# Moving half B's DMA transposes, down weights and attention steps in a fused attention and feed-forward kernel

### What does this kernel compute?

```python
x = x + _L0_attn_ref(_layernorm(x, axis=-1), Wq, Wk, Wv, Wo, bo, lq1, lq2, lk1, lk2)
x = x + _L0_ffn_ref(_layernorm(x, axis=-1), w_gate, w_up, w_down)

# attention: over the heads of one token, not over tokens
att = jnp.einsum('bnqd,bnkd->bnqk', q, k)          # 32 x 32 for each token
att = softmax(att)
diff = att[:, :, :H, :H] - lam * att[:, :, H:, H:]
out = jnp.einsum('bnah,bhnd->bnad', diff, v)
out = out * rsqrt(mean(out * out) + EPS) * (1.0 - LAM_INIT)
return out.reshape(b, n, DIM) @ Wo.T + bo

# feed-forward
h = silu(x @ w_gate) * (x @ w_up)
h_sparse = _sparsify_2to4(h)                       # keeps the 2 largest of each 4
return h_sparse @ w_down
```

### What was edited?

Three things move. The transposes of blocks 4 to 7 stand at other places in the SyncE queue: one goes ahead of the first weight tile `w` whose tile `w - 8` is last read at block 21, 25, 33 or 43 or later (by the old rule 9, 16, 28 and 44). The norm pieces of blocks 6 and 7 and the loads of their input move with them. In the pairs, the weights of the pair two after down pairs 1 and 2 of each quarter are issued ahead of these pairs' staging loads. Steps 9 to 15 of the attention start at other blocks, the parts of B's steps have other offsets (and two of A's parts too), and the second norm's last chunks are spread in another way.

```diff
--- before.py
+++ after.py
@@ -53,7 +53,7 @@
 NB = len(BLOCKS)
 
 AT_O, AT_G = AT["o", 0, 0], AT["g", 0, 0]
-BASE = ([AT["q", 1, 0] + 2 + 4 * u for u in range(8)] + [AT_O + o for o in (-1, 4, 10, 20, 27, 33, 41, 49)])
+BASE = ([AT["q", 1, 0] + 2 + 4 * u for u in range(8)] + [AT_O + o for o in (-1, 5, 11, 18, 26, 34, 43, 51)])
 KD_AT = [b - 5 for b in BASE]
 KD_AT[8] = AT["k", 1, 15] + 1
 V4_AT = [b - 1 for b in BASE]
@@ -64,12 +64,12 @@
 IN_SPLIT = [n + k for n, hf in DSPLIT.items() for k in range(1, TOGETHER[hf])]
 
 PART_NAMES = ("shift", "exp", "weights", "values0", "values1", "meansq0", "meansq1", "apply0", "apply1")
-STEP_AT = [(0, 0, 1, 4, 6, 5, 7, 5, 7)] * 8 + [(0, 1, 2, 5, 8, 6, 10, 7, 11), (0, 2, 3, 6, 9, 7, 11, 8, 12), (0, 2, 3, 6, 7, 7, 11, 9, 13), (0, 2, 4, 8, 10, 9, 11, 10, 14), (0, 1, 3, 5, 9, 7, 11, 8, 12), (0, 2, 3, 6, 9, 8, 11, 8, 12), (0, 2, 3, 6, 10, 7, 11, 6, 11), (0, 3, 3, 6, 8, 7, 11, 8, 12)]
+STEP_AT = [(0, 0, 1, 4, 6, 6, 7, 5, 6)] * 8 + [(0, 1, 1, 5, 7, 6, 9, 7, 11), (0, 2, 2, 5, 7, 6, 9, 7, 10), (0, 1, 2, 6, 8, 9, 12, 10, 12), (0, 3, 5, 8, 10, 10, 11, 11, 12), (0, 2, 4, 6, 9, 8, 11, 8, 12), (0, 2, 3, 6, 9, 8, 11, 9, 12), (0, 0, 2, 5, 6, 6, 9, 5, 9), (0, 2, 1, 4, 7, 5, 9, 7, 11)]
 
 STEPS_BEFORE_LN2 = (11, 16)
 
-LN2_CHUNKS = {0: {2: range(0, 16)}, 1: {2: range(0, 3), 3: range(3, 6), 4: range(6, 9), 5: range(9, 12),
-                                       6: range(12, 14), 7: range(14, 16)}}
+LN2_CHUNKS = {0: {2: range(0, 15), 6: range(15, 16)},
+              1: {2: range(0, 3), 3: range(3, 7), 4: range(7, 10), 5: range(10, 13), 7: range(13, 16)}}
 
 ACT_SUMS_AT = {AT["d", 1, 3 + 2 * k]: k for k in range(4)}
 FIRST_SUMS_AT = NB - 3
@@ -113,9 +113,10 @@
 
 FIRST_T_AT = {8 + k: k for k in range(4)}
 XRES_AT = (3, 6, 9, 12)
-LN1_PIECES = {4: (5, 5, 7, 7), 5: (12, 12, 14, 14), 6: (16, 20, 24, 26), 7: (30, 34, 38, 42)}
-LN1_RSTD = {4: 6, 5: 13, 6: 22, 7: 36}
-LN1_LOAD = {6: 8, 7: 17}
+LN1_PIECES = {4: (5, 5, 7, 7), 5: (12, 12, 14, 14), 6: (18, 22, 28, 30), 7: (32, 34, 38, 42)}
+LN1_RSTD = {4: 6, 5: 13, 6: 24, 7: 36}
+LN1_LOAD = {6: 14, 7: 20}
+TRANSPOSE_AFTER = {4: 21, 5: 25, 6: 33, 7: 43}
 K_STAGED = 12
 LAID_A = NCH + K_STAGED
 
@@ -164,7 +165,7 @@
 TILES = weight_tiles()
 VB_TILES = [w for w, (k, i, first, last) in enumerate(TILES) if k == "v" and BLOCKS[first][1] == 1 and i % 4 < 3]
 W0 = len(TILES)
-TRANSPOSE_AT = {b: next(w for w in range(8, W0) if TILES[w - 8][3] >= LN1_PIECES[b][3] + 2) for b in range(4, 8)}
+TRANSPOSE_AT = {b: next(w for w in range(8, W0) if TILES[w - 8][3] >= TRANSPOSE_AFTER[b]) for b in range(4, 8)}
 TILE_OF = {}
 for _w, (_k, _i, _first, _last) in enumerate(TILES):
     for _n in range(_first, _last + 1):
@@ -526,8 +527,13 @@
                     e.dma_start(stg[slot][:, :], acc_d[di % 8][:, 512 * (t % 4):512 * (t % 4 + 1)]
                                 ).then_inc(st_in[slot], 16)
 
+            def masks_before_stage(n):
+
+                return n >= 0 and PAIRS[n][0] == "d" and NTH[PAIRS[n]] % 8 in (1, 2)
+
             for n in range(NP):
-                stage_loads(n - 2)
+                if not masks_before_stage(n - 2):
+                    stage_loads(n - 2)
                 kind, q, x = PAIRS[n]
                 for k in range(2):
                     w = W0 + 2 * n + k
@@ -538,6 +544,8 @@
                     tile = 16 * q + (x + 8 * k if kind == "d" else 2 * x + k)
                     dst = p_weights(n, k)[:, :]
                     e.dma_start(dst, w_dram[kind][tile]).then_inc(w_in[w % NSLOT], 16)
+                if masks_before_stage(n - 2):
+                    stage_loads(n - 2)
             for n in (NP, NP + 1):
                 stage_loads(n - 2)
             for t in range(92, 96):
```

### What does the profiler show before the change?

The page is one execution under the profiler, slowest core; times in us unless marked ns, Lnnn a source line. Parts: engine busy times, 40 slices in busy tenths (PEclk is TensorE's granted clock), DMA queues, the critical chain, the costliest instruction groups (busy, mean ns, idle before and its releaser), DMA issues.

```text
span 1707.0 us, 28017 instructions; the slowest of 8 cores (1695.4 to 1707.0 us)
## 1 busy us (share of the span) xinstructions
PE 1675.6 (98%) x9262; PEld 805.9 (47%) x9262; DVE 1088.8 (64%) x1672; ACT 502.1 (29%) x776; POOL 204.3 (12%) x281
## 2 busy tenths in 40 slices
PE   6899999999999999999999999999999999999998
PEld 3388644444444444444444444444444444444443
DVE  4277566388675465335367778557777745787774
ACT  3155566523453111000122223122222211222211
POOL 1133444310100101001000000110000111000021
PEclk9999999999999999999999999999999999999999
DMA  9975778776756646445422226862223686222286
GB/s 297 167 240 180 207 239 255 230 241 204 257 172 235 197 152 198 156 150 191 166 99 74 99 75 194 241 231 85 89 93 106 184 245 213 75 99 74 87 256 225
DMA packets 96442, 297.76 MB, mean 174 GB/s; under 512 B 19888, under 2 KB 20144, under 8 KB 94384
## 3 DMA queue, kind: packets, MB, share of 16 engines
q1 hardware_dynamic: 79312, 236.20, 44.6%
q0 software_dynamic: 16992, 59.78, 10.6%
HBM read 247.71 MB, written 37.75 MB: 167 GB/s over the span
## 4 chain that ended last, share of the span: by engine, by line
PE 91%; DMA 3%; DVE 3%; issue 1%; ACT 1%; SPq 0%; DVEq 0%; POOL 0%; ACTq 0%; POOLq 0%
PE pd L770 29%; PE pd L822 17%; PE lg L822 14%; PE po L822 10%; PE pm L822 7%; PE pd L757 4%; PE pd L698 2%; PE lg L698 2%; DMA ws<-wd 1%; PE po L698 1%; PE pm L698 1%; DMA ws<-wq 1%; PE pd L786 1%; PE pd L640 1%; DVE tcb L1158 1%
## 5 line engine op out<-in xcount | busy, mean ns | idle before, releaser
L770 PE MATMUL pd<-act,ws 128*128 128x512 bf16 (+1 forms) x2048 | 451.5, 379 | 0.6 <-DVE act L1162 0.2
L770 PEld LDWEIGHTS pd<-act,ws 128*128 128x128 bf16 (+1 forms) x2048 | 198.6, 98 | 236.1 <-issue 1.2
L616 POOL DMA_DIRECT2D acc<-stg x64 | 34.6, 542 | 570.5 <-DVE stg L1352 502.5
L757 PE MATMUL pd<-ws,act 128*128 128x512 bf16 (+1 forms) x448 | 99.0, 379 | 1.4 <-ACT vtk L1006 1.4
L822 PE MATMUL po<-act,ws 128*128 128x512 f16 x384 | 90.7, 379 | 0.0
L822 PE MATMUL pm<-act,ws 128*128 128x512 f16 x384 | 90.7, 379 | 0.0
L822 PE MATMUL pd<-act,sw 128*128 128x512 f16 x384 | 90.7, 379 | 0.0
L822 PE MATMUL pd<-actt,ws 128*128 128x512 f16 x384 | 90.7, 379 | 0.0
L822 PE MATMUL lg<-actt,ws 128*128 128x512 f16 x384 | 90.7, 379 | 0.0
L770 PE MATMUL pd<-hid,ws 128*128 128x512 bf16 x384 | 83.7, 379 | 0.0
L1442 DVE TENSOR_TENSOR hid<-gs,pd 128x512 bf16<-128x512 f32 x32 | 21.8, 685 | 93.7 <-PE pd L770 93.6
(11 more groups left out here) (263 smaller groups left out, 2744.9 us busy)
## 6 DMA issues: line engine op xcount, KB each, us to landing
ws<-wg SPq DMA_DIRECT2D x80, 512.0 KB, 3.9
ws<-wu SPq DMA_DIRECT2D x80, 512.0 KB, 4.1
ws<-wd SPq DMA_DIRECT2D x80, 512.0 KB, 5.3
ws<-wv SPq DMA_DIRECT2D x48, 512.0 KB, 5.7
stg<-acc SPq DMA_DIRECT2D x96, 256.0 KB, 7.1
ws<-wq SPq DMA_DIRECT2D x32, 512.0 KB, 6.2
ws<-wk SPq DMA_DIRECT2D x32, 512.0 KB, 5.0
ws<-wo SPq DMA_DIRECT2D x32, 512.0 KB, 5.5
```

The costliest lines, as they stand in the source:

```text
L616: e.dma_start(dst, stg[STG_SLOT[t]][:, :]).then_inc(st_out[STG_SLOT[t]], 16)
L757: ins = e.matmul(bank[:, :], lhs[:, tok:tok + 128], rhs[:, 512 * (c % 4):512 * (c % 4 + 1)], start=(c == 0), stop=(c == NCH - 1))
L770: ins = e.matmul(bank[:, :], lhs[:, 128 * c:128 * (c + 1)], rhs, start=(c == 0), stop=(c == NCH - 1))
```

### What were the times without the change?

| what | value |
| --- | --- |
| time, median of 3 runs | 1706.96 us (1705.32 to 1708.83) |
| time of the profiled execution | 1708.36 us |
| its span, slowest core (6) | 1707.0 us |
| TensorE busy | 1675.6 us, 98% of the span |
| VectorE busy | 1088.8 us, 64% |
| ScalarE busy | 502.1 us, 29% |
| GpSimd busy | 204.3 us, 12% |
| chain that ended last | TensorE 91%, DMA 3%, VectorE 3% |
| core 6, TensorE busy 80 to 84 us, 84 to 90 us | 0.00 us, 4.87 us |
| core 6, granted clock 84 to 90 us | 0.51 |
| core 6, TensorE busy 540 to 560 us | 17.76 us |
| longest wait of TensorE on core 6, at the start | 11.3 us, for VectorE's first norms |
| TensorE waiting for B's first keys, core 6 | 1.1 us |
| two pairs of queries of A, core 6 (100.52 to 113.12 us) | 12.6 us |

### Faster or slower?

Run time stayed within half a per cent, down by 0.34%.

The changed kernel took 1701.3 us (median of 13 runs), the kernel before 1708.71 us beside it: a ratio of 0.9966, 95% interval 0.9954 to 0.9978. So it is 0.34% faster, some 6 us. The forecast of 1698 us had the direction right and was 3.3 us too low.

A forecast was written before the change was run, and what follows sets the result against it. TensorE, busy 98% of the span, bounds the kernel. Core 6 loses 6.3 + 3 of 1707.0 us, core 4 some 8 of 1704.1, both reaching 1695 to 1697; with 1.4 above span this gives 1698 us, range 1694 to 1703.5.

The forecast's parts named there:

- Only idle time and clock can be won, since TensorE is 98% busy: Whole kernel: TensorE is busy 98% of the span, so only its idle time or time at the lower clock can be won.
- The slowest core sets the time; query weights behind a transpose of 18.7 us cost it 6.3 us and 3 us of clock: First query pair, core 6: half B's first transpose holds SyncE 18.72 us; TensorE idles 6.34 us, half clock about 3 more.
- Down weights behind staging cost up to 3.2 us: Near the end, core 4: 3.2 us of stall on down weights queued behind staging that waits for masks; the change removes it.
- The attention places have little to win: Attention steps, moved one to three blocks: TensorE waits only about 1 us there, for half B's first keys.
- And a little to lose: Same attention stretch: moving the steps may also cost a little; no size was given.
- All cores come to the undisturbed span: Whole kernel: cores 6 and 4, at 1707.0 and 1704.1 us, both come to the undisturbed 1695 to 1697 us.
- A transpose among the pairs may hold the queue as long as the first did and stall a pair: Query pairs: 18.72 us hold plus 4.5 us landing against 18.9 of cover, at two of four transposes: 1713 us; slower 0.04.

### Why was the prediction right in its direction and 3.3 us too low?

The main cause of the measured 0.34%: the same work is done, but stalls of TensorE of 2 to 6 us on late DMA transfers, most of them followed by a slower clock, are gone but for one: four of the eight cores had them in the profiled execution before, one has one after. The chip waits for the slowest of eight, and that one fell from 1705.8 to 1699.7 us in the median, while the quickest stayed (1695.8 and 1696.0). There were three such stalls before, at the first query weights, at half B's first keys and at the down weights near the end, and by the medians each part that was put back by itself was missed: with the attention places put back it kept a ratio of 0.9977, with the down weights put back 0.9992, with half B's attention places alone put back 0.9975, against 0.9966. The transposes were not put back by themselves; what they do is read from the run that moved them alone. Only the down weights stand clear of the noise by this measure: the interval of the whole change is 0.9954 to 0.9978, that without the attention places 0.9967 to 0.9986, that without half B's 0.9964 to 0.9986, that without the down weights 0.998 to 1.0004. That the attention places carry part of the gain rests on the medians of the slowest core (1702.9 and 1702.2 us against 1699.7) and on the waits.

- **Only idle time and clock can be won, since TensorE is 98% busy.** Right. Busy times of the engines and bytes moved are the same before and after.
- **The slowest core sets the time; query weights behind a transpose of 18.7 us cost it 6.3 us and 3 us of clock.** Right in what the stall costs and that the order can take it away: with the transposes alone moved no core waited for these weights, and the ratio was 0.9986 (interval 0.9971 to 1.0001). The reason given is incomplete. The length of the hold does not decide: before, the first transpose held the queue for 12.0 to 13.2 us on four cores that did not wait, and for 7.2 us on one that waited 2.2 us though its weights were issued 4.8 us after the transpose had left the queue. What the three waiting cores share is that the weights took 13.9 to 17.0 us to land, behind a transpose that itself took 23.2 to 30.7 us (15.5 to 21.4 on the five others) beside the 1 MB input load of block 6. With the transposes left in front and only the input loads moved (block 6's from block 8 to block 14, with the norm pieces), the stall was gone too, at 0.9985.
- **Down weights behind staging cost up to 3.2 us.** Right, and larger than it looked: with that part alone put back, five of eight cores waited 2.8 to 3.9 us and the slowest core was 4.4 us later. Here too the landing has most of it: a tile that was waited for took 24.6 us, and the down weights issued from 1617 to 1628 us landed in a median of 12.0 to 17.5 us per core, against 6.2 to 8.8 us in the changed kernel.
- **The attention places have little to win.** This step failed. I read 1.1 us on the slowest core of one execution, as the wait for half B's first keys. On core 2 of the same profile it was 2.5 us. With the attention places alone put back the slowest core was at 1702.9 us instead of 1699.7. In that kernel's profile three cores waited 2.4 to 2.8 us for the keys, with about 1.6 us of clock on two of them, and came to 1700.4 us at most; its slowest two, at 1702.9 and 1702.4 us, had waited 2.4 us for value weights and 2.0 us for down weights, and 2.2 us at the pairs and 1.7 us for down weights. So the places keep more than one stall away, and how much each is worth is open. Alone, the same part brought nothing: 0.09% slower, interval -0.02% to 0.19%.
- **And a little to lose.** Right and not counted: half B's places bring a wait of 0.8 us for the second norm's sums and 0.4 us for a squared value on each core. The median core span of the changed kernel is 1697.9 us, not the 1695 to 1697 that the sum took from undisturbed cores. This makes some 1.3 us of the 3.3 us by which the forecast was too low.
- **All cores come to the undisturbed span.** Nearly: 7 of 96 spans are over 1700 us, against 105 of 208 before. But the maximum of eight lies 1.8 us above the median core, and the sum took the one for the other. That is the larger term that was mis-sized. From the changed kernel's own spans, 1697.9 + 1.8 + 1.4 (time above span) gives 1701.1 against 1701.3 measured; it takes the miss apart and tests nothing.
- **A transpose among the pairs may hold the queue as long as the first did and stall a pair.** Both were seen on one core of the profiled execution, 14.3 us of queue and a stall of 4.9 us, but the one did not make the other: the weights were issued at least 5.4 us before that hold began, behind one of 5.1 us, and took 19.1 us in the median to land, where the forecast put 4.5. Two of twelve executions are above 1705 us. The other seven cores had transposes of at most 7.4 us there and no stall at the pairs. The forecast took the third transpose of the kernel before as its measure (3.63 us); the second, among the pairs as well, held the queue for 13.13 us on the same core without a stall. The later input loads have a part in it: in the changed kernel that of block 7 is issued 0.2 to 0.3 us behind the first transpose on every core, which then holds the queue for 5.1 to 7.4 us. With the transposes moved and the loads left at their old blocks, it is issued some 11 us ahead of it, the first transpose takes 3.3 to 3.8 us, and none on any of eight cores more than 4.2 us.

The spans also fall in pairs. In the kernel before, cores 1, 4 and 6 waited for query weights and their neighbours 0, 5 and 7 did not, and each of the three had begun earlier (14.11, 13.91 and 13.71 us of idle TensorE in the first 40 us, against 15.51, 16.15 and 16.36). Being early is not enough: core 3 had 14.38 us, its neighbour 2 had 15.04, and neither waited. In 58 executions of the kernel before, 216 of the 232 neighbouring pairs had one core above 1699 us and the other below, against 694 of 1392 pairs of cores that are no neighbours; in the changed kernel it was 13 of 48. With the transposes alone moved, the spans of the neighbours 0 and 1, 2 and 3, 4 and 5, 6 and 7 were 1694.0 and 1701.0, 1699.9 and 1695.4, 1695.7 and 1701.6, 1694.1 and 1699.5. The Trainium skill, in "HBM Reference", section "Specifications (TRN2)", says that the two cores of a pair share one memory domain and its bandwidth. The pairing of spans agrees with it; no run here had a core's neighbour idle, so that one slows the other is argued, not shown.

The Trainium skill, in "DMA: Bandwidth & Descriptors", section "Issuing engines are not separate DMA queues", says that transfers issued by SyncE and by GpSimd end on the same 16 DMA engines and interleave. The run with only the input load moved agrees: that load is issued by GpSimd, the transposes and weights by SyncE, and with it later the first transpose held SyncE's queue for 6.5 to 8.4 us on the eight cores, against 7.2 to 18.7 us in the kernel before, and the query weights behind it landed in a median of 6.5 to 9.1 us, against 5.5 to 14.0.

### What carries over to other kernels?

Where the slowest of several cores sets the time, look at the waits of every core, not of the slowest one alone: each stall that is removed uncovers the next, and a part that brings nothing by itself can be worth more than its cost with the others in place. A stall that depends on two transfers meeting can be taken away at either; look then at what the moved one meets at its new place. How long a transfer takes to land has to be read beside the time at which it is issued. When a sum starts from undisturbed cores, add the scatter of the maximum, and count the small waits that the new order puts on all of them.

### What did the runs show of the hardware that had not been expected?

- A DMA transpose of one 128x2048 block held the SyncE queue for anything from 2.8 to 18.7 us, the longest where the DMA engines were full: 1.22 of their time busy while only 83 GB/s were moved.
- With a transpose and a load of 1 MB in flight, weight tiles of 512 KB issued after them took 13.9 to 17.0 us to land on three cores of the kernel before and 19.1 us in the median on one core of the changed kernel. The transpose in front of them took 21.5 to 30.7 us to land there, though it held the queue for only 5.1 us on one of these cores and 7.2 us on another.
- A tile of 512 KB, which lands in 3.9 to 6.2 us in the median of the kernel before, took 22.7 and 24.6 us among staging loads.
- A wait of TensorE has no fixed price in clock. After waits of 2.84, 3.94, 4.91 and 5.08 us, slices of 5 us came out at a granted clock of 0.66 to 0.71, and after one of 2.21 us (query weights, core 4 of the kernel before) the next 2 us at 0.50; after waits of 3.23 us (value weights, core 6 of the run without half B's places) and 3.39 us (down weights, core 1 of the run with the transposes alone) it stayed at 1.00, as after 1.3 us for keys.
